# Decoder layers on eight cores: the third quad's projection placed before the first quad's value product, and its squares before that product's copy

## The chip, the cores and the metric

The kernel runs on the 8 cores of one Trainium2 chip, four on each of its two dies. Every core computes one of eight sequences, and no core waits for another. A core has TensorE (PE, its weight loads shown apart as PEld), VectorE (DVE), ScalarE (ACT), GpSimd (POOL) and SyncE (SP, which only issues DMAs); the engines run their own queues in program order and meet at semaphores. The metric is device microseconds (us) of the slowest core, the median of several runs.

## The reference, cut to what matters

Eight attention blocks with linear attention and a cross-attention stage come first. They are not touched. Then six local-attention layers run, each followed by a gated feed-forward:

```python
def attn_layer(x, Wqkv, qs, ksc, Wo):
    q, k, v = split(x @ Wqkv, 3)            # 16 heads of 64, 128 tokens per core
    q = l2norm(q) * qs ; k = l2norm(k) * ksc
    q = q * cos * scale + rotate_half(q) * sin * scale
    k = k * cos / scale + rotate_half(k) * sin / scale
    out = softmax(mask(8 * q @ k.T)) @ v    # window of 32 tokens back
    return out @ Wo

for i in range(6):
    x = attn_layer(shift_tokens(x), ...) + x
    x = ffn_layer(shift_tokens(x), ...) + x
```

## The kernel before

**Tiling.** A core holds its 128 tokens x 128 features in one tile. `xs` is the shifted input of a layer, features on the partitions. The 16 heads are worked as four *quads* of four heads, numbered t = 0 to 3. For a quad, one 128x512 product gives queries and keys of its four heads (`queries_keys`, L425); quad 0 comes as two 128x256 products, keys first (`first_keys` L410, `first_queries` L414). Another 128x512 product per quad (`values`, L435) multiplies `xs` by values and output projection folded into one matrix, `wvo`.

**One quad's way through the engines.** PE writes queries and keys into a PSUM bank. ACT squares them into SBUF (L644 for quad 0, `squares` L649 for the others). DVE sums the squares per head (L908; `norms` L895) and multiplies the bank by the rotary tables in two products (L910 for each half of quad 0; `rotate` L901), whose ends count up the semaphore `ab_ready`. POOL adds the two (`add`, L1051) and guards the sums against zero (L1046). ACT takes a logarithm and an exponential for the inverse norms (`logs` L656, `inverse_norms` L660). POOL scales the keys (`normalise_k`, L1057), PE transposes (`turn_qk`, L445), ACT or DVE copies the result to SBUF (`fetch_qk`, L671 or L933), PE adds the scores to the window mask (`masks` L459, `scores` L468), DVE takes row maxima (`maxima`, L923) and scales them (L926), ACT does the exponentials (`exps`, L679). Later PE transposes the weights and sums over the values (`turn_p`, `weigh`). ACT copies each value product to SBUF (`fetch_v`, L664).

**Buffers.** `queries_keys(l, t)` writes bank (t + 1) % 2, so quad 1 goes to bank 0, and quad 2 to bank 1. Quad 0's keys lie in bank 1, its queries in bank 4. That is why quad 2's product waits for both rotary products of quad 0's keys:

```python
if t == 2:
    pe.wait_ge(*at("ab_ready", "k0", l))
```

The value products of quads 0 and 1 go to banks 6 and 7; they wait for nothing of their own. The squares of quad 2 have a buffer of their own (`sq3[2]`).

**Order of the work.** It is written out by hand: each engine has a function `layer(l)` that lists its steps. An engine that waits in one step holds back every later step. The two functions that the change touches are `layer` under `@block.tensor` (L503) and `layer` under `@block.scalar` (L700). DVE's list for the same stretch is: quad 0's norms and rotation, `rotate(1)`, `norms(1)`, `norms(2)`, `guard(1)`, `rotate(2)`, `maxima(0)`. POOL's is: `add` of quad 0, `normalise_k(0)`, `add(1)`, `guard(2)`, `normalise_k(1)`, `add(2)`.

Of the kernel before, what the change touches and what calls it, by code (L numbers as in the profile page):

```python
# [111 lines left out]
def ln_layer(n):  # L112
    return LN_LOC + 1 + n
# [20 lines left out]
def program(nc, A):  # L134
    ctx = ExitStack()
    with ctx:
# [5 lines left out]
        def sem(name):  # L142
            if name not in sems:
                sems[name] = ctx.enter_context(nc.semaphore(name))
            return sems[name]
# [104 lines left out]
        def by(kind, item):  # L250


            return sem(f"{kind}_{MAKERS[kind][item]}")

        def at(kind, item, l):

            own = [i for i, engine in MAKERS[kind].items() if engine == MAKERS[kind][item]]
            return by(kind, item), (2 if kind == "ab_ready" else 1) * (len(own) * l + own.index(item) + 1)  # L260
# [3 lines left out]
        def _(pe):  # L264
# [152 lines left out]
            def queries_keys(l, t):  # L417

                if t == 1:
                    pe.wait_ge(sem("xa_ready"), l + 1)  # L420
                if t == 2:
                    pe.wait_ge(*at("ab_ready", "k0", l))
                if t == 3:
                    pe.wait_ge(*at("ab_ready", 1, l))
                pe.matmul(ps[(t + 1) % 2][:, :], xs[:, :], w3[l % SLOTS][:, W_QK + 512 * t:W_QK + 512 * t + 512],  # L425
                          start=True, stop=True).then_inc(by("qk_ps", t), 1)

            def values(l, t):


                if t == 2:
                    pe.wait_ge(*at("v_sb", 0, l))
                if t == 3:
                    pe.wait_ge(*at("ab_ready", 2, l))
                pe.matmul(ps[V_BANKS[t]][:, :], xs[:, :], wvo[:, l, 4 * t:4 * t + 4, :].rearrange("p h f -> p (h f)"),  # L435
                          start=True, stop=True).then_inc(by("v_ps", t), 1)
# [69 lines left out]
            def layer(l):  # L506
                w = w3[l % SLOTS]
                pe.wait_ge(sem(f"w3_in{l}"), 16)
                pe.wait_ge(sem("xs_lo"), l + 1)
                pe.wait_ge(sem("xs_hi"), l + 1)  # L510
                first_keys(l)
                first_queries(l)
                queries_keys(l, 1)
                values(l, 0)
                queries_keys(l, 2)
                values(l, 1)
                masks(l, 0)
                turn_qk(l, 0)
                queries_keys(l, 3)
                scores(l, 0)  # L520
                values(l, 2)
                turn_qk(l, 1)
                masks(l, 1)
                scores(l, 1)
                turn_qk(l, 2)
                values(l, 3)
                masks(l, 2)
                scores(l, 2)
                turn_qk(l, 3)
                turn_p(l, 0)  # L530
                masks(l, 3)
                scores(l, 3)
                residual(l)
                turn_p(l, 1)
                pe.wait_ge(*at("pt_sb", 0, l))
                weigh(l, 0)
                turn_p(l, 2)
                pe.wait_ge(*at("pt_sb", 1, l))
                weigh(l, 1)
                turn_p_half(l, 0)  # L540
                turn_p_half(l, 1)
                pe.wait_ge(*at("pt_sb", 2, l))
                weigh(l, 2)
                pe.wait_ge(*at("v_sb", 3, l))
                pe.wait_ge(*at("pt_sb", "3a", l))
                weigh(l, 3, 0, 2, "3a")
                pe.wait_ge(*at("pt_sb", "3b", l))
                weigh(l, 3, 2, 2, "3b")

                keep_clock(FILL_XMS, 4)  # L550
                pe.wait_ge(sem("xms_lo"), l + 1)
                pe.wait_ge(sem("xms_hi"), l + 1)
                pe.transpose(ps[X_BANK][:, 0:D], xms[:, :], ident).then_inc(sem("x_ps"), 1)
                keep_clock(FILL_LN3, 4)
                turn_norm(ln_layer(l))

                last = l == LAYERS - 1
                pe.wait_ge(sem("xmid_ready"), l + 1)
                if last:
                    pe.matmul(ps[0][:, 0:D], xmid[:, :], ident, start=True, stop=False)  # L560
                    pe.matmul(ps[0][:, 0:D], ones_row[:, :], rows[:, R_B2:R_B2 + D], start=False, stop=False)
                else:
                    pe.matmul(ps[0][:, 0:S], ident, xmid[:, :], start=True, stop=False)
                keep_clock(FILL_XNF, X_BANK)
                pe.wait_ge(sem("xnf_ready"), l + 1)
                for half, banks in ((DI, (2, 3, 4)), (0, (6, 7, 5))):
                    for (o, m), b in zip(DI_CHUNKS, banks):
                        pe.matmul(ps[b][0:m, 0:S], w[:, W_G3 + half + o:W_G3 + half + o + m], xnf[:, :],  # L568
                                  start=True, stop=True).then_inc(sem("g3_ps" if half else "a3_ps"), 1)
                keep_clock(FILL_UU, X_BANK)  # L570
                for c, (o, m) in enumerate(DI_CHUNKS):
                    pe.wait_ge(sem("uu_ready"), 3 * l + c + 1)
                    down = w[0:m, W_D3 + D * c:W_D3 + D * c + D]
                    up = uu3[0:m, c, :]
                    mm_ = pe.matmul(ps[0][:, 0:S], up if last else down, down if last else up, start=False, stop=(c == 2))
                mm_.then_inc(sem("f3_ps"), 1)
                if not last:
                    keep_clock(FILL_XS, X_BANK)
# [6 lines left out]
        def _(act):  # L585
# [72 lines left out]
            def inverse_norms(l, t, h, of):  # L658
                act.wait_ge(*at("log", of, l))
                act.activation(inv3[t][:, h], lg3[t][:, h], ACT.Exp, scale=-0.5).then_inc(by("inv", of), 1)  # L660

            def fetch_v(l, t):
                act.wait_ge(*at("v_ps", t, l))
                act.activation(v3[:, 4 * t:4 * t + 4, :], ps[V_BANKS[t]][:, :].rearrange("p (h f) -> p h f", h=4), ACT.Copy)\  # L664
                    .then_inc(by("v_sb", t), 1)
# [35 lines left out]
            def layer(l):  # L701
                every = slice(0, 8)
                first_squares(l, KQ_BANKS[0], K_HEADS, "k0")
                first_squares(l, KQ_BANKS[1], Q_HEADS, "q0")
                logs(l, 0, K_HEADS, "k0")
                squares(l, 1)
                inverse_norms(l, 0, K_HEADS, "k0")
                fetch_v(l, 0)
                logs(l, 0, Q_HEADS, "q0")
                squares(l, 2)  # L710
                inverse_norms(l, 0, Q_HEADS, "q0")
                fetch_v(l, 1)
                fetch_qk(l, 0)
                logs(l, 1, every, 1)
                squares(l, 3)
                inverse_norms(l, 1, every, 1)
                logs(l, 2, every, 2)
                fetch_v(l, 2)
                inverse_norms(l, 2, every, 2)
                fetch_qk(l, 1)  # L720
                exps(l, 0)
                logs(l, 3, every, 3)
                inverse_norms(l, 3, every, 3)
                exps(l, 1)
                fetch_qk(l, 3)
                exps(l, 2)
                exps(l, 3)
                fetch_p(l, 2)
                fetch_v(l, 3)
                fetch_p_half(l, 0)  # L730
                fetch_p_half(l, 1)
                act.wait_ge(*at("av_ps", "3b", l))
                act.activation(xms[0:64, :], ps[0][0:64, 0:S], ACT.Copy).then_inc(sem("xms_lo"), 1)
                act.preload_act_table_set(GELU_SET)
                for c, ((o, m), b) in enumerate(zip(DI_CHUNKS, (2, 3, 4))):
                    act.wait_ge(sem("g3_ps"), 3 * l + c + 1)
                    act.activation(gl3[0:m, c, :], ps[b][0:m, 0:S], ACT.Gelu,
                                   bias=par3[0:m, l, Q_BG + c:Q_BG + c + 1]).then_inc(sem("gl_sb"), 1)
                if l < LAYERS - 1:
                    act.preload_act_table_set(EXP_SET)  # L740
                    act.wait_ge(sem("f3_ps"), l + 1)
                    act.activation(xs[0:64, :], ps[0][0:64, 0:S], ACT.Identity, bias=par3[0:64, l, Q_B2:Q_B2 + 1])\
                        .then_inc(sem("xs_lo"), 1)
# [416 lines left out]
```

## Time and profile before

| | |
|---|---|
| time before, median of 3 runs | 312.95 us (312.84 to 313.05) |
| the profiled execution's own time | 313.03 us |
| span of the profiled core (core 1, the slowest) | 311.2 us |
| spans of the eight cores | 310.2 to 311.2 us |
| PE, DVE, ACT, POOL busy in the span | 90%, 58%, 56%, 25% |
| mean granted TensorE clock, cores 0 to 7 | 0.898 to 0.904 |

The span runs from the first to the last instruction of the core. The profiled execution's time is 1.8 us above the span of its slowest core, and 0.08 us above the median of the runs. PE's busy share says little here, since the kernel fills PE's waits with products of a constant (L274) whose results nobody reads. What bounds a stretch is read from the chain of waits: the work that ended last, followed back from the end, each step to what released it.

### The profile page before, as it was taken

What the parts mean: (1) busy time and instruction counts of PE and PEld (TensorE: products, weight loads), DVE (VectorE), ACT (ScalarE), POOL (GpSimd) and SP (SyncE); (2) the same over time, 40 slices, a digit from 0 to 9 for tenths busy, and PEclk for the clock granted to TensorE, in tenths of its full rate; (3) what the DMA queues carried; (4) which work ended last, traced back from release to release, by engine and by line L of the source; (5) the groups of instructions that cost most, each with busy time, mean ns of one, the idle gap of its engine ahead of it and who ended that gap; (6) DMA issues with size and microseconds to landing.
All of it is one profiled execution on the core that took longest, in us unless ns stands there. A gap on an engine that the chain in (4) does not pass through costs nothing.

```text
span 311.2 us, 4704 instructions; the slowest of 8 cores (310.2 to 311.2 us)
## 1 busy us (share of the span) xinstructions
PE 281.0 (90%) x1640; PEld 183.7 (59%) x1640; DVE 180.4 (58%) x520; ACT 174.6 (56%) x495; POOL 77.6 (25%) x131
## 2 busy tenths in 40 slices
PE   2998887988879888999999999999999999999896
PEld 1565454655657644447765775587549755965574
DVE  2434535335354335698368827883787388647963
ACT  1243432556657531268467846694668467855782
POOL 1010120101201010373035304520551055105510
PEclk9999999999999999888888888888888888888899
DMA  6999950031333000000032004100500050000000
GB/s 116 298 336 367 323 199 2 1 109 35 127 137 135 3 0 0 0 0 3 1 122 86 0 2 155 50 2 1 197 11 0 0 207 0 1 2 0 0 3 8
DMA packets 4633, 23.65 MB, mean 76 GB/s; under 512 B 897, under 2 KB 1793, under 8 KB 3073
## 3 DMA queue, kind: packets, MB, share of 16 engines
q1 hardware_dynamic: 4610, 23.36, 22.1%
q8 instruction: 13, 0.21, 0.3%
q14 instruction: 10, 0.08, 0.1%
HBM read 23.29 MB, written 0.07 MB: 75 GB/s over the span
## 4 chain that ended last, share of the span: by engine, by line
PE 64%; DVE 22%; issue 6%; ACT 4%; POOL 2%; DMA 1%; SPq 0%; POOLq 0%; DVEq 0%
PE ps L274 11%; PE ps L502 7%; PE ps L425 6%; PE ps L468 4%; PE ps L435 4%; PE ps L568 3%; DVE mx L923 3%; PE ps L333 3%; PE ps L483 3%; PE ps L338 2%; DVE wf L901 2%; DVE off L926 2%; PE ps L268 2%; PE ps L445 2%; PE ps L282 2%
## 5 line engine op out<-in xcount | busy, mean ns | idle before, releaser
L274 PE MATMUL ps<-ident_h 128*128 128x512 bf16 x223 | 64.9, 415 | 0.2 <-ACT wvo L593 0.2
L1016 POOL TENSOR_TENSOR ln_r<-mv,minus_half 128x1 f32<-128x1 f32 x25 | 13.8, 553 | 145.3 <-DVE mv L759 145.3
L274 PEld LDWEIGHTS ps<-ident_h 128*128 128x128 bf16 x223 | 21.8, 106 | 20.9 <-issue 8.0
L1051 POOL TENSOR_TENSOR wf<-wf 128x512 f32<-128x512 f32 (+1 forms) x30 | 31.6, 1053 | 5.2 <-DVE wf L910 2.6
L435 PE MATMUL ps<-wvo,xs 128*128 128x512 f32 x48 | 29.6, 702 | 0.0
L502 PE MATMUL ps<-pt,w 128*128 128x128 f32 x192 | 28.6, 305 | 0.0
L502 PEld LDWEIGHTS ps<-pt,w 128*128 128x128 f32 x192 | 26.5, 218 | 0.4
L901 DVE TENSOR_TENSOR wf<-ps,tabs 128x512 f32<-128x512 f32 x36 | 23.0, 678 | 0.0
L923 DVE TENSOR_REDUCE mx<-ps 128x2 f32<-128x256 f32 x48 | 18.0, 417 | 7.8 <-PE ps L468 7.3
L468 PEld LDWEIGHTS ps<-qkt 64*128 64x128 f32 x192 | 14.5, 214 | 12.5 <-ACT qkt L671 9.5
L425 PE MATMUL ps<-w,xs 128*128 128x512 f32 x36 | 21.6, 687 | 0.0
L794 DVE TENSOR_TENSOR yy<-act,ps 128x128 f32<-128x128 f32 x16 | 4.6, 288 | 28.8 <-ACT act L610 21.1
L468 PE MATMUL ps<-qkt 64*128 64x128 f32 x192 | 19.6, 330 | 1.5 <-DVE qkt L933 0.4
L664 ACT ACTIVATE w<-ps 128x512 f32<-128x512 f32 x24 | 14.4, 600 | 11.3 <-PE ps L435 11.3
L607 ACT ACTIVATE hh<-ps,par 128x128 f32<-128x128 f32 x32 | 9.1, 368 | 18.9 <-PE ps L333 18.9
L445 PE MATMUL ps<-cst,wf 128*128 128x128 f32 x96 | 17.1, 308 | 1.6 <-POOL wf L1057 1.6
L268 PE MATMUL ps<-cst,xn 128*128 128x128 f32 x25 | 8.5, 339 | 10.3 <-DVE xn L761 5.6
L1057 POOL TENSOR_TENSOR wf<-wf,inv 128x256 f32<-128x256 f32 x24 | 14.7, 613 | 12.3 <-ACT inv L660 11.8
L445 PEld LDWEIGHTS ps<-cst,wf 128*128 128x128 f32 x96 | 12.2, 153 | 8.0 <-issue 4.0
L268 PEld LDWEIGHTS ps<-cst,xn 128*128 128x128 f32 x25 | 3.5, 141 | 21.5 <-DVE xn L761 16.9
L1046 POOL TENSOR_SCALAR ss<-ss 128x4 f32<-128x4 f32 (+1 forms) x24 | 5.6, 233 | 40.2 <-DVE ss L908 36.0
L599 ACT ACTIVATE ekq<-ps,minus_one 128x128 f32<-128x128 f32 x16 | 5.1, 364 | 17.6 <-PE ps L316 17.6
(189 smaller groups left out, 584.2 us busy)
## 6 DMA issues: line engine op xcount, KB each, us to landing
w<-in_w_dram SPq DMA_DIRECT2D x6, 1557.0 KB, 7.9
wf<-in_wf_dram SPq DMA_DIRECT2D x6, 1024.0 KB, 5.9
w<-in_w_dram SPq DMA_DIRECT2D x7, 768.0 KB, 15.5
w<-in_w_dram SPq DMA_DIRECT2D x1, 576.0 KB, 6.6
qks<-in_qk_scale_dram SPq DMA_DIRECT2D x1, 384.0 KB, 19.8
cst<-in_consts_dram SPq DMA_DIRECT2D x1, 320.0 KB, 7.1
w<-in_w_dram SPq DMA_DIRECT2D x1, 192.0 KB, 4.4
tok<-in_x_dram SPq DMA_DIRECT2D x1, 64.0 KB, 2.0
```

The source lines that it names most:

```text
L268: pe.transpose(ps[5][:, 0:S], xn[:, :], ident).then_inc(sem("xnt_ps"), 1)
L274: pe.matmul(ps[bank][:, :].rearrange("p (h t) -> p h t", h=4), ident_h[:, :], ident_h[:, :].unsqueeze(1).to_broadcast([128, 4, 128]), star ...
L425: pe.matmul(ps[(t + 1) % 2][:, :], xs[:, :], w3[l % SLOTS][:, W_QK + 512 * t:W_QK + 512 * t + 512], start=True, stop=True).then_inc(by("qk ...
L435: pe.matmul(ps[V_BANKS[t]][:, :], xs[:, :], wvo[:, l, 4 * t:4 * t + 4, :].rearrange("p h f -> p (h f)"), start=True, stop=True).then_inc(b ...
L445: m = pe.transpose(ps[2 + t % 2][:, 128 * i:128 * i + 128], a3[t][:, 2 * i:2 * i + 2, :].rearrange("p a e -> p (a e)"), ident)
L468: m = pe.matmul(ps[S_BANKS[t % 2][p]][:, S * j:S * j + S], qkt[t % 2][f, j, :], qkt[t % 2][f, 2 + j, :], start=False, stop=True, skip_grou ...
L502: m = pe.matmul(ps[0][:, 0:S], v3[:, 4 * t + h, :], pt3[t % 2][:, h, :], start=False, stop=(t == QUADS - 1 and h == 3))
L664: act.activation(v3[:, 4 * t:4 * t + 4, :], ps[V_BANKS[t]][:, :].rearrange("p (h f) -> p h f", h=4), ACT.Copy)\
L901: dve.tensor_tensor(dst[t][:, :, :].rearrange("p (c h) e -> p c h e", c=2), bank, tabs[:, l, i, :, :].unsqueeze(2).to_broadcast([128, 2, 4 ...
L923: st.mark(dve.tensor_reduce(mx3[t][:, p, :], scores, AX.X, ALU.max))
L1051: pool.tensor_tensor(a, a, b[:, :, ::-1, :], ALU.add).then_inc(by("added", of), 1)
L1057: pool.tensor_tensor(a3[t][:, K_HEADS, :], a3[t][:, K_HEADS, :], inv3[t][:, K_HEADS].unsqueeze(2).to_broadcast([128, 4, DH]), ALU.mult)\
```

## The change

Two lines move, one on PE and one on ACT, in each of the six layers. No instruction is added or taken away, and DVE, POOL and SP have the same queues as before.

```diff
                 queries_keys(l, 1)
+                queries_keys(l, 2)
                 values(l, 0)
-                queries_keys(l, 2)
                 values(l, 1)
...
                 inverse_norms(l, 0, K_HEADS, "k0")
-                fetch_v(l, 0)
                 logs(l, 0, Q_HEADS, "q0")
                 squares(l, 2)
                 inverse_norms(l, 0, Q_HEADS, "q0")
+                fetch_v(l, 0)
                 fetch_v(l, 1)
```

On PE, at the head of the first layer, before the change (`w3_0` holds the layer's projection weights, `ps0` and `ps1` are PSUM banks 0 and 1, and what a row waits for stands in brackets):

```order
L410 MATMUL ps1<-w3_0,xs 128x256 [waits xs_hi,xs_lo,w3_in0]
L414 MATMUL ps4<-w3_0,xs 128x256
L425 MATMUL ps0<-w3_0,xs 128x512 [waits xa_ready]
L435 MATMUL ps6<-wvo,xs 128x512
L425 MATMUL ps1<-w3_0,xs 128x512 [waits ab_ready_dve]
L435 MATMUL ps7<-wvo,xs 128x512
L459 MATMUL ps4<-winmask_h,ident_h 128x256 [waits ab_ready_dve]
```

The same place with the change:

```order
L410 MATMUL ps1<-w3_0,xs 128x256 [waits xs_hi,xs_lo,w3_in0]
L414 MATMUL ps4<-w3_0,xs 128x256
L425 MATMUL ps0<-w3_0,xs 128x512 [waits xa_ready]
L425 MATMUL ps1<-w3_0,xs 128x512 [waits ab_ready_dve]
L435 MATMUL ps6<-wvo,xs 128x512
L435 MATMUL ps7<-wvo,xs 128x512
L459 MATMUL ps4<-winmask_h,ident_h 128x256 [waits ab_ready_dve]
```

Quad 2's product, which waits for DVE, moved up by one place, so quad 0's value product now stands behind that wait.

On ACT, in the same layer, before (`w` in these rows is the buffer of squares or of values, `lg` and `inv` are logarithms and inverse norms):

```order
L649 ACTIVATE w<-ps 128x512 [waits qk_ps_pe]
L660 ACTIVATE inv_0<-lg_0 128x4 [waits log_act]
L664 ACTIVATE w<-ps 128x512 [waits v_ps_pe]
L656 ACTIVATE lg_0<-ss_0 128x4 [waits guarded_pool]
L649 ACTIVATE w<-ps 128x512 [waits qk_ps_pe]
L660 ACTIVATE inv_0<-lg_0 128x4 [waits log_act]
L664 ACTIVATE w<-ps 128x512 [waits v_ps_pe]
L671 ACTIVATE qkt<-ps 128x512 [waits qkt_ps_pe]
```

And with the change:

```order
L649 ACTIVATE w<-ps 128x512 [waits qk_ps_pe]
L660 ACTIVATE inv_0<-lg_0 128x4 [waits log_act]
L656 ACTIVATE lg_0<-ss_0 128x4 [waits guarded_pool]
L649 ACTIVATE w<-ps 128x512 [waits qk_ps_pe]
L660 ACTIVATE inv_0<-lg_0 128x4 [waits log_act]
L664 ACTIVATE w<-ps 128x512 [waits v_ps_pe] x2
L671 ACTIVATE qkt<-ps 128x512 [waits qkt_ps_pe]
```

Quad 0's value copy moved down by three places, behind the squares of quad 2, and now stands directly before quad 1's value copy.

## Rows read from the trace of the kernel before

**Rows 1.** The page's first part: busy time, share, instructions.

```profile
PE 281.0 (90%) x1640; PEld 183.7 (59%) x1640; DVE 180.4 (58%) x520; ACT 174.6 (56%) x495; POOL 77.6 (25%) x131
```

**Rows 2.** Chain of waits, whole span: start us, us, what (five pieces).

```profile
129.06 0.67 PE ps L410 x2
...
191.45 1.05 PE ps L435 x2
192.50 1.05 PE ps L425 x2
...
198.11 1.07 DVE off L926
...
280.24 0.79 PE ps L410 x2
```

**Rows 3.** Timeline of PE, third layer: start, us, instruction, count, [idle before].

```profile
189.70 0.70 PE L414 MATMUL ps<-w,xs 128*128 128x256 f32 x2
190.23 1.23 PE L425 MATMUL ps<-w,xs 128*128 128x512 f32 x2
191.28 1.23 PE L435 MATMUL ps<-wvo,xs 128*128 128x512 f32 x2
192.33 1.22 PE L425 MATMUL ps<-w,xs 128*128 128x512 f32 x2
...
199.74 0.83 PE L468 MATMUL ps<-qkt 64*128 64x128 f32 x8
```

**Rows 4.** Timeline of PE's weight loads, third layer.

```profile
189.06 0.34 PEld L410 LDWEIGHTS ps<-w,xs 128*128 128x128 f32 x2 [0.57 <-issue]
```

**Rows 5.** Timeline of DVE, third layer.

```profile
190.67 0.75 DVE L910 TENSOR_TENSOR wf<-ps,tabs 128x256 f32<-128x256 f32 x2
...
193.51 1.39 DVE L895 TENSOR_REDUCE ss<-w 128x8 f32<-128x512 f32 x2
...
197.24 0.76 DVE L923 TENSOR_REDUCE mx<-ps 128x2 f32<-128x256 f32 x2 [1.01 <-PE ps L468]
...
200.89 0.74 DVE L923 TENSOR_REDUCE mx<-ps 128x2 f32<-128x256 f32 x2
```

**Rows 6.** Timeline of ACT, third layer.

```profile
193.59 0.60 ACT L649 ACTIVATE w<-ps 128x512 f32<-128x512 f32 x1 [0.36 <-PE ps L425]
...
196.48 0.60 ACT L649 ACTIVATE w<-ps 128x512 f32<-128x512 f32 x1 [0.36 <-PE ps L425]
```

**Rows 7.** Timeline of POOL, third layer.

```profile
197.32 0.61 POOL L1057 TENSOR_TENSOR wf<-wf,inv 128x256 f32<-128x256 f32 x1 [2.09 <-ACT inv L660]
197.89 1.27 POOL L1051 TENSOR_TENSOR wf<-wf 128x512 f32<-128x512 f32 x1
```

**Rows 8.** Timeline of PE, first layer.

```profile
130.85 1.02 PE L435 MATMUL ps<-wvo,xs 128*128 128x512 f32 x2
...
132.57 1.11 PE L435 MATMUL ps<-wvo,xs 128*128 128x512 f32 x2
133.50 0.43 PE L459 MATMUL ps<-winmask_h,ident_h 128*128 128x256 bf16 x2
133.94 0.72 PE L445 MATMUL ps<-cst,wf 128*128 128x128 f32 x4
```

**Rows 9.** Timeline of PE's weight loads, first layer.

```profile
131.47 0.43 PEld L425 LDWEIGHTS ps<-w,xs 128*128 128x128 f32 x2 [0.43 <-DVE wf L910]
```

**Rows 10.** Timeline of DVE, first layer.

```profile
130.68 0.75 DVE L910 TENSOR_TENSOR wf<-ps,tabs 128x256 f32<-128x256 f32 x2
```

**Rows 11.** Timeline of POOL, first layer.

```profile
133.18 0.61 POOL L1057 TENSOR_TENSOR wf<-wf,inv 128x256 f32<-128x256 f32 x1
```

**Rows 12.** Windows: stretch, length, busy of PE, PEld, DVE, ACT, POOL, PEclk.

```profile
120.00:123.60 3.60, 2.57 (x16) 1.69 (x16) 1.73 (x13) 0.94 (x3) 0.00 (x0) 1.00 0.00 0
123.80:127.00 3.20, 3.20 (x8) 0.88 (x7) 2.39 (x15) 0.00 (x0) 1.01 (x1) 0.50 0.00 0
...
133.20:136.00 2.80, 2.80 (x13) 1.27 (x13) 2.80 (x6) 1.81 (x6) 2.03 (x4) 0.81 0.00 0
```

## The prediction

> **What bounds the kernel now.** I read the busy shares first, then the chain of waits, then the timelines of the engines in the third layer, which stands for layers two to six, and in the first, which differs. PE is busy for 90% of the span [rows 1], but fillers are counted in that, so the share proves nothing. The chain does: at the head of a layer it runs through PE's products one after the other, quad 0's value product (1.05 us from 191.45) and quad 2's projection (1.05 us from 192.50) among them [rows 2]. It then goes on to the turning of quad 0, quad 3's projection, the scores, and DVE's maxima. So whatever PE loses there, the layer loses, unless a wait further on hides it. There are six layers, the first beginning at 129.06 and the last at 280.24 [rows 2].
>
> Two waits further on matter. DVE's first maxima come after 1.01 us of idle time, released by the scores on PE [rows 5]; so DVE has time to spare before them. And the scaling of those maxima, an instruction on 4 columns, takes 1.07 us in the chain [rows 2], from 198.11 to 199.18, while POOL's addition for quad 2 runs from 197.89 to 199.16 [rows 7]. The two end together: I read that as DVE held up by POOL's instruction.
>
> **The change part by part.** Nothing is added, so only order and waits cost. No DMA and no step of DVE, POOL or SP moves.
>
> *PE.* Quad 2's projection now follows quad 1's directly, and has to wait for the two rotary products of quad 0's keys, which empty its bank. In the third layer these end at 190.67 + 0.75 = 191.42 [rows 5]. In the first layer the trace has this very wait: the products end at 130.68 + 0.75 = 131.43 [rows 10], and the load of quad 2's weights starts at 131.47, released by them [rows 9]; the lag is 0.04. So in the third layer the load could start at 191.46. The next product on PE started at 191.28 before [rows 3]: PE would stand still where it now runs quad 0's values, which wait for nothing. Before the change the same wait ended 0.87 us ahead of quad 2's product at 192.33 [rows 3] and cost nothing; its cover was that value product, and the cover is gone.
>
> After a real wait the weight load lies open too. The first product of the layer shows it: from its load at 189.06 [rows 4] to the start of the next product at 189.70 pass 0.64, and from there to the following one, of the same size, 0.53 (190.23 less 189.70) [rows 3]. The open load costs 0.11. So quad 2's stream begins at 191.46 + 0.11 = 191.57, and PE is late by 191.57 - 191.28 = **0.29 us**. Both value products then run back to back, and the mask that follows them is late by the same amount. I take this for layers two to six, 5 x 0.29 = 1.45 us; their pattern repeats.
>
> In the first layer PE runs faster, its value product starting at 130.85 [rows 8], while DVE does not, so the wait is longer: 131.47 + 0.11 - 130.85 = 0.73. Part of it is hidden. The two masks end about 133.50 + 0.26 = 133.76 (two at the 0.13 that the turning's products are apart), and the turning starts at 133.94 [rows 8], held by POOL's scaled keys, ready at 133.18 + 0.61 = 133.79 [rows 11]. POOL does not move, so 0.18 of the delay is absorbed. The granted clock fell to 0.81 around 133.1 [rows 12]; quad 1's value product, 0.93 before (132.57 to 133.50 [rows 8]), would run wholly after the fall, at the 1.05 of rows 2, if the fall stays where it is in time: 0.12 more. First layer: 0.73 - 0.18 + 0.12 = **0.67 us**.
>
> Is the delay hidden later? Quad 3's projection, the scores and the maxima follow PE's order. POOL's addition, which holds the scaling, starts after the scaling of quad 1's keys, and POOL sat idle 2.09 us for that, until ACT's inverse norms [rows 7]; these come after ACT's squares of quad 3, which waited 0.36 for PE [rows 6]. So both ways into the scaling of the maxima move with PE, and I take no slack.
>
> *ACT.* The squares of quad 2 can start about 0.75 us earlier: PE's product now ends near 191.57 + 1.23 = 192.8 instead of 192.33 + 1.22 = 193.55, and they started at 193.59 [rows 3, 6]. What this frees is the second of DVE's two sums, which takes its turn right after the first (1.39 for two from 193.51 [rows 5]): at most 0.1 us, and it ends in front of the 1.01 us idle time. Worth nothing. The value copy of quad 0 moves down beside time in which ACT waits for PE; its first reader is the value sum late in the layer, and bank 6 is wanted again only by quad 2's value product, 4 us on. Cost nothing; if that cover went, it would be one copy of 0.60.
>
> *Sum.* 0.67 + 1.45 = 2.12 us. On the profiled execution's own time, 313.03 + 2.12 = 315.15 us; the median of the runs is 0.08 lower, so 312.95 + 2.12, and I say **315.1 us**, 0.7% slower.
>
> *Bounds.* If the open load cost nothing, 0.18 x 5 + (0.62 - 0.18 + 0.12) = 1.46: 314.4. If each product's second weight load lay open as well, another 0.11 six times: 2.78, 315.7. I stay at one open load, since the nearest row, the layer's first product, shows exactly one.
>
> **A rule weighed.** The row shows the load that waits for DVE starting only at 131.47, after its release [rows 9], and 0.11 between a load and the full stream [rows 3, 4]. The Trainium skill, "TensorE: Matmul & The Clock Gate", section "Architectural detail: the array is 16× 32×32, not 1× 128×128", says that PE's queue can pull weight loads ahead of products still running. By that rule, if it reached past the wait, the load would be hidden and the sum would be the lower bound; by the rows it is 2.12.
>
> **The rivals.**
>
> *The load is hidden.* Stall of 0.18 instead of 0.29: 314.4 us. For: loads run ahead of products throughout rows 3 and 4. Against: the semaphore holds the load itself in rows 9.
>
> *The delay stays in the shadow of POOL's addition.* The scaling of the maxima is ready at 198.11 and done at 199.18 [rows 2]. If POOL's addition kept its place in time, scores later by 0.29 would still be in time for 199.18, five layers would lose nothing, and the first would keep at most 0.67: 313.0 to 313.6 us. It decides if POOL's scaling of quad 1's keys does not follow PE. Against: its 2.09 us of idle time end at ACT [rows 7], and ACT's at PE [rows 6].
>
> *The scaling gets ahead of POOL's addition: not slower.* It issues at 198.11, the addition at 197.89, 0.22 ahead [rows 2, 7]. Were the order reversed, the scaling would lose some 0.9 of its 1.07. The next maxima, at 200.89 [rows 5], can come forward only to the end of the second scores, 199.74 + 0.83 = 200.57 [rows 3]: 0.32 back per layer against 0.29 lost, 312.95 + 2.12 - 6 x 0.32 = 313.1 us. If what follows gained the full 0.9, it would be faster, near 309.7. It decides when the addition comes 0.22 later relative to the scores. Against: both follow the same product on PE, so their distance should stay.
> The Trainium skill, "SBUF — State Buffer", section "Who interferes with whom", says that between DVE and GpSimd whichever issues first keeps the shared port for the whole instruction. The ends at 199.16 and 199.18 agree.
>
> *The clock falls.* Before the layers, the granted clock stood at 0.50 (the 1.2 GHz level) in 123.8 to 127.0, and PE had been busy 2.57 of 3.60 us ahead of it [rows 12]. Should the new 0.73 us stop cost one such stretch, half of some 3.4 us is 1.7 more: 316.8 us. Against: it takes far more idle time than 0.73 in those rows.
>
> **How the numbers follow.** Forecast 315.1: 0.73. Hidden load, 314.4: 0.10. Shadow of the addition: 0.07. Scaling first: 0.06, half of it faster. Clock: 0.04. The range 314.2 to 315.9 takes the forecast with both bounds and a little for the first layer's terms, and leaves out 0.17. A difference of 0.2%, 0.6 us, is about what a measurement can tell from none. Faster 0.03; within 0.2%, 0.07 + 0.03 = 0.10; slower 0.73 + 0.10 + 0.04 = 0.87.
>
> **What would show it.** In the changed profile, quad 2's weight load (L425) should stand released by DVE's L910 in all six layers, not in one; the value product of the third layer should start some 1.34 us (1.05 + 0.29) later after quad 1's than before; ACT's second L649 should come earlier, but DVE's maxima still be released by PE after over 1 us; the layer should take 0.3 us longer from start to start; the scaling of the maxima should still take 1.07. The prediction is wrong if layers are not longer although that wait is there, or if the scaling takes 0.2.

## The result and the profile after

The changed kernel takes 303.26 us (median of four runs, 302.81 to 303.41), beside 313.0 for the kernel before in the same session (312.84 to 313.31): a ratio of 0.9685, 95% interval 0.9669 to 0.9702. It is 3.1% faster where 0.7% slower was forecast, and far outside the range. In two later sessions the ratio came out as 0.9680 and 0.9686.

The wait that the prediction priced is there and has about the size that it was given. What paid for it about five times over is the clock of PE. The span line of the page after, and its row of the granted clock over 40 slices (tenths of full speed, 9 is 90% or more):

```profile
span 301.4 us, 4704 instructions; the slowest of 8 cores (300.2 to 301.4 us)
...
PEclk9999999999999999799999999999999999999999
```

The same row on the page before:

```profile
PEclk9999999999999999888888888888888888888899
```

In the row of before, the eights begin in slice 17 and end in slice 38: most of the layers ran below full clock. After has no such stretch. The one slice with a 7 lies ahead of the layers, like the stretch at 0.50 in [rows 12]; it is there in two of the eight cores. The windows, cut at the same times, put numbers on it. Columns: stretch, length, busy time of PE, PEld, DVE, ACT and POOL with counts, granted clock, DMA share and GB/s. First the kernel before (core 1, the slowest):

```profile
127.20:133.00 5.80, 5.32 (x18) 2.62 (x16) 3.59 (x11) 2.78 (x9) 2.20 (x5) 1.00 0.00 0
133.20:292.00 158.80, 154.56 (x829) 101.85 (x827) 109.98 (x267) 105.72 (x337) 54.89 (x83) 0.81 0.11 41
292.20:311.00 18.80, 15.88 (x115) 11.82 (x113) 10.58 (x31) 10.86 (x38) 3.48 (x4) 1.00 0.02 5
```

and the changed kernel (core 7, the slowest):

```profile
127.20:133.00 5.80, 4.87 (x17) 2.27 (x15) 3.55 (x12) 2.10 (x8) 1.94 (x5) 1.00 0.00 0
133.20:292.00 158.80, 144.77 (x904) 94.23 (x903) 118.20 (x289) 114.93 (x371) 58.03 (x86) 1.00 0.11 41
292.20:301.40 9.20, 6.67 (x43) 4.46 (x41) 3.05 (x10) 2.43 (x5) 0.57 (x1) 0.99 0.03 9
```

Before, the granted clock stood at 0.81 of the 2.4 GHz level for 158.8 us and was 1.00 on either side. In the middle stretch, PE issues 904 products after against 829 before and is busy 9.8 us less. All eight cores of the profiled execution before fell like this, between 132.6 and 133.9 us, for 159.05 to 159.41 us each; after, none did.

**Where the time came from.** The chain of waits gives the layers' starts (start us, us, what):

```profile
129.32 0.68 PE ps L410 x2
157.82 0.68 PE ps L410 x2
186.17 0.68 PE ps L410 x2
214.50 0.68 PE ps L410 x2
...
271.17 0.68 PE ps L410 x2
```

The first layer takes 28.50 us against 29.66 before (-1.16); layers two to five 28.33 to 28.35 against 30.37 to 30.40 (-8.17 in all); the last stretch, from the sixth layer's start to the end of the span, 30.2 against 31.0 (-0.7 before rounding; [rows 2] has its start before). The sum is about -10.1; the layers begin 0.26 later, and the spans differ by 9.8.

Two opposite effects are in this, and the runs of the kernel before show them apart. In 17 of its 60 runs beside the experiments, one or two of the four pairs of cores (0 and 1, 2 and 3, and so on) kept the full clock; the run's time stayed as it was, since it is that of the slowest core. The spans of those 38 cores have a median of 298.2 us (297.3 to 299.4), those of the 442 cores that fell 310.5. The changed kernel's cores, all at full clock, have 300.85 (300.5 in the two later sessions). So **the clock gives 12.3 us, and the change itself costs 2.3 to 2.65 of them**. Where a ratio stands with an interval below, it leaves out runs that stand over 1.5% above the fastest of their kernel or have one die over 1% longer than the other at a lower clock; the text gives such runs beside it.

**The wait itself.** Timeline of PE after, first layer and third layer (start, us, instruction, count, idle time before with its releaser):

```profile
130.26 1.02 PE L425 MATMUL ps<-w,xs 128*128 128x512 f32 x2
131.74 1.12 PE L425 MATMUL ps<-w,xs 128*128 128x512 f32 x2 [0.46 <-DVE wf L910]
132.70 1.88 PE L435 MATMUL ps<-wvo,xs 128*128 128x512 f32 x4
...
187.11 1.02 PE L425 MATMUL ps<-w,xs 128*128 128x512 f32 x2
188.43 1.12 PE L425 MATMUL ps<-w,xs 128*128 128x512 f32 x2 [0.30 <-DVE wf L910]
189.39 1.88 PE L435 MATMUL ps<-wvo,xs 128*128 128x512 f32 x4
```

Products of 512 columns that run one behind the other at full clock start 0.86 apart (131.71 and 132.57, the starts of quad 2's projection and the product after it in the first layer before). After, two such distances take 189.39 - 187.11 = 2.28 instead of 1.72 in the third layer, a pause of **0.56 us**, and 132.70 - 130.26 = 2.44 in the first, a pause of **0.72**. The open weight load is in both: from the start of quad 2's projection to the product after it pass 0.96 (188.43 to 189.39) instead of 0.86. What the loads of L425 waited for, over the whole program (durations in ns: least, median, most; then the releaser with the idle time in us and the number of waits):

```profile
L425 PEld LDWEIGHTS ps<-w,xs x36: 186/190/192, 130.0 to 276.8; 128*128 128x128 f32 x36
its engine sat idle before it (us, times) until:
  DVE wf L910: 6.9, 6
```

Six times, once a layer, as forecast. The chain of the third layer after now runs through that release, which it did not before [rows 2]:

```profile
187.71 0.67 DVE wf L910 x2
188.38 0.04 issue
188.43 1.12 PE ps L425 x2
189.55 1.72 PE ps L435 x4
...
193.48 0.77 DVE mx L923 x2
...
194.34 1.17 DVE off L926
```

### The profile page after: what moved, and what is told of

Read it like the earlier page. It is cut to its first block, busy times and chain, and to the rows that moved or that the text cites. A ratio compares the mean times of both kernels' runs of the same rounds, so it can differ in the third digit from the quotient of the medians.

```text
span 301.4 us, 4704 instructions; the slowest of 8 cores (300.2 to 301.4 us)
## 1 busy us (share of the span) xinstructions
PE 261.2 (87%) x1640; PEld 168.3 (56%) x1640; DVE 180.6 (60%) x520; ACT 174.5 (58%) x495; POOL 77.5 (26%) x131
## 4 chain that ended last, share of the span: by engine, by line
PE 51%; DVE 27%; ACT 9%; issue 7%; POOL 3%; DMA 2%; SPq 0%; POOLq 0%; DVEq 0%; ACTq 0%
PE ps L274 7%; PE ps L502 6%; PE ps L425 4%; PE ps L468 4%; PE ps L435 3%; DVE mx L923 3%; PE ps L333 3%; PE ps L483 3%; DVE off L926 3%; PE ps L338 3%; PE ps L268 2%; POOL ln_r L1016 2%; DVE wf L901 2%; ACT L740 2%; PE ps L282 2%
## 5 line engine op out<-in xcount | busy, mean ns | idle before, releaser
L274 PE MATMUL ps<-ident_h 128*128 128x512 bf16 x223 | 61.5, 398 | 0.2 <-ACT wvo L593 0.2
L502 PE MATMUL ps<-pt,w 128*128 128x128 f32 x192 | 25.0, 278 | 0.0
L435 PE MATMUL ps<-wvo,xs 128*128 128x512 f32 x48 | 24.2, 606 | 0.0
L502 PEld LDWEIGHTS ps<-pt,w 128*128 128x128 f32 x192 | 22.8, 192 | 0.7
L425 PE MATMUL ps<-w,xs 128*128 128x512 f32 x36 | 19.0, 610 | 2.0 <-DVE wf L910 2.0
L468 PE MATMUL ps<-qkt 64*128 64x128 f32 x192 | 17.2, 297 | 3.6 <-DVE qkt L933 2.7
L468 PEld LDWEIGHTS ps<-qkt 64*128 64x128 f32 x192 | 12.6, 186 | 13.2 <-ACT qkt L671 8.8
L445 PE MATMUL ps<-cst,wf 128*128 128x128 f32 x96 | 15.2, 281 | 4.2 <-POOL wf L1057 4.2
L445 PEld LDWEIGHTS ps<-cst,wf 128*128 128x128 f32 x96 | 10.3, 141 | 10.0 <-issue 5.1
```

Of the source, the lines that this page charges most:

```text
L274: pe.matmul(ps[bank][:, :].rearrange("p (h t) -> p h t", h=4), ident_h[:, :], ident_h[:, :].unsqueeze(1).to_broadcast([128, 4, 128]), star ...
L445: m = pe.transpose(ps[2 + t % 2][:, 128 * i:128 * i + 128], a3[t][:, 2 * i:2 * i + 2, :].rearrange("p a e -> p (a e)"), ident)
L468: m = pe.matmul(ps[S_BANKS[t % 2][p]][:, S * j:S * j + S], qkt[t % 2][f, j, :], qkt[t % 2][f, 2 + j, :], start=False, stop=True, skip_grou ...
L502: m = pe.matmul(ps[0][:, 0:S], v3[:, 4 * t + h, :], pt3[t % 2][:, h, :], start=False, stop=(t == QUADS - 1 and h == 3))
```

## The experiments

Theory after the result: the pause in PE keeps the granted clock at 1.00. Its rivals: the new order of products does it, or ACT's earlier squares, or the changed kernel met a quieter chip. "Fallen pairs" below are pairs of cores with a mean granted clock under 0.95 in a run, out of four per run. Edits are against the kernel before unless the text says otherwise; those that begin with "the change" are against the changed kernel.

**One part at a time.** Only PE's half of the change:

```diff
                 queries_keys(l, 1)
+                queries_keys(l, 2)
                 values(l, 0)
-                queries_keys(l, 2)
```

> Only the PE move; ACT keeps its old order. Pause theory (the pause that the new wait puts into PE at each layer's head keeps the granted clock from falling to 0.81): granted clock 1.00 through the layers, 303.3 us, within 0.6. Squares theory (the earlier squares on ACT make the gain, or make the clock stay): clock falls around 133 us as before, 313 us or up to 315.

Measured: 302.83 us (302.81 to 303.30), ratio 0.9693 [0.9671, 0.9715], 0 of 16 pairs fallen.

Only ACT's half:

```diff
-                fetch_v(l, 0)
                 logs(l, 0, Q_HEADS, "q0")
                 squares(l, 2)
                 inverse_norms(l, 0, Q_HEADS, "q0")
+                fetch_v(l, 0)
```

> Only the ACT move; PE keeps its old order, so there is no pause. Pause theory: clock falls to 0.81 around 133 us, 313.0 us within 0.3. Squares theory: clock 1.00, or at least 2 us faster than before.

Measured: 312.82 us (312.45 to 313.29), 1.0002 [0.9992, 1.0012], 46 of 48 pairs fallen. ACT's half does nothing.

The old order of products on both engines, with the wait alone put where the change has it:

```diff
                 queries_keys(l, 1)
+                pe.wait_ge(*at("ab_ready", "k0", l))
                 values(l, 0)
```

> Both engines in the old order, but quad 0's value product waits for the rotary products of quad 0's keys, as quad 2's projection does in the change: the pause without the change of order. Pause theory: clock 1.00, 303.3 us within 0.6. Order theory (the order of the products behind the pause matters): clock falls, 313.0 + 2.1 = 315.1 us.

Measured: 302.96 us (302.78 to 302.99), 0.9691 [0.9672, 0.9710], 0 of 16 pairs fallen. PE, first layer, quad 1's projection and quad 0's values:

```profile
129.92 1.02 PE L425 MATMUL ps<-w,xs 128*128 128x512 f32 x2
131.40 1.12 PE L435 MATMUL ps<-wvo,xs 128*128 128x512 f32 x2 [0.46 <-DVE wf L911]
```

They start 1.48 us apart, as quad 1's and quad 2's projections do in the change (130.26 and 131.74). (L911 is L910 of before; the wait added a line.) The order of the products is not needed: **the wait alone gives the whole effect**. All three ran on one chip, with the kernel before falling in 48 of 52 pairs between them; a quieter chip is excluded.

**Filling the pause.** If it is standing still that counts, work in the gap should bring the fall back. The change, with a real product of 320 columns (the layer's input by quad 1's weights; its result goes to bank 2, which the turning of quad 0 overwrites):

```diff
                 queries_keys(l, 1)
+                pe.matmul(ps[2][:, 0:320], xs[:, :], w[:, W_QK + 512:W_QK + 832],
+                          start=True, stop=True)
                 queries_keys(l, 2)
```

> The change, with the pause filled by a product of the same kind whose result nobody reads (320 columns of the layer's input by its projection weights, into a free bank). Pause theory: no pause, so the clock falls to 0.81 near 133 us; there the product takes 0.66 us (1.05 x 320/512), so 313.0 + 6 x 0.66 = 317 us. Order theory: clock stays at 1.00 and the product fits into the 0.57 us pause, 303.3 us.

Measured: 303.05 us once, and 316.41 to 316.80 five times; 8 of 24 pairs fell. The product lies in the gap of the first layer (core 5; quad 2's projection follows at 130.94, again 1.48 us behind quad 1's at 129.46):

```profile
130.32 0.70 PE L514 MATMUL ps<-w,xs 128*128 128x320 f32 x2
```

The cores of the profiled run (span, mean granted clock):

```profile
core 3: 300.6 us, clock 1.000
core 4: 313.7 us, clock 0.905
core 5: 314.6 us, clock 0.905
core 6: 300.1 us, clock 0.994
core 7: 300.8 us, clock 1.000
```

The same program on the same chip at the same time runs both ways, and it is a pair of cores that falls: 4 and 5 did, 6 and 7 of the same die did not. Windows of core 5, around the fall at 133.0 us and after its end:

```profile
130.50:132.90 2.40, 2.40 (x7) 1.02 (x7) 2.40 (x7) 1.66 (x6) 1.90 (x5) 1.00 0.00 0
133.20:160.00 26.80, 26.07 (x154) 18.21 (x153) 17.34 (x43) 17.94 (x57) 7.64 (x11) 0.81 0.00 1
292.40:300.00 7.60, 6.15 (x50) 4.07 (x48) 7.22 (x16) 6.29 (x25) 4.51 (x7) 1.00 0.00 0
```

The fall is the one of before again, 0.81 from the first layer and 1.00 at the end. So the filled gap brings it back, though not in every pair.

The change, with three fillers on constants in the gap (`keep_clock` multiplies the identity by itself; the call's first number is how many):

```diff
                 queries_keys(l, 1)
+                keep_clock(3, 2)
                 queries_keys(l, 2)
```

> The change, with the pause filled by three of the kernel's own fillers (identity in bf16 by identity, into a free bank). If any work of PE in the pause brings the fall back: clock 0.81 from near 133 us, three fillers of 0.26 us per layer, 313.0 + 6 x 0.79 = 317.7 us. If what PE computes counts: clock 1.00, fillers of 0.215 us fill 0.65 of a 0.57 us pause, 303.3 + 6 x 0.08 = 303.7 us.

Measured: 303.52 us (303.14 to 303.57), 0.9697 [0.9682, 0.9711], 0 of 16 pairs fallen, a layer 28.43 us against 28.35 for the change. The first layer's gap, from quad 1's projection at 130.16 to quad 2's at 131.66:

```profile
131.02 0.81 PE L274 MATMUL ps<-ident_h 128*128 128x512 bf16 x3
```

PE has work in the gap and the clock stays. So "PE must stand still" is too narrow: what PE does in the gap matters. The two fills differ in their data and also in their number type (f32 and bf16), and they ran on two chips, so these runs alone don't show which property of the work counts. (Chip: before fell in 48 of 52 pairs beside e4 and in 32 of 32 beside e5.) The Trainium skill, "TensorE: Matmul & The Clock Gate", section "Part 1: The HAM clock gate (the "warmup" mystery)", describes a peak-current limiter that takes a die to 13/16 of the clock once three of its cores run dense products, and that operands of all zeros or all ones do not set off. The level agrees (13/16 is 0.8125; the windows show 0.81). The fill that kept the clock, an identity, is mostly zeros, which points the same way, but no run here has all zeros or all ones. By that page of the Trainium skill the whole die falls and stays there as long as the load lasts; here it was single pairs of cores (4 and 5, not 6 and 7), for a stretch that ended with the load still on (1.00 again in 292.40 to 300.00).

**Which pause does it.** The change in the first layer alone, the old order in the others:

```diff
                 queries_keys(l, 1)
-                values(l, 0)
-                queries_keys(l, 2)
+                if l == 0:
+                    queries_keys(l, 2)
+                    values(l, 0)
+                else:
+                    values(l, 0)
+                    queries_keys(l, 2)
```

with `fetch_v(l, 0)` on ACT moved under the same condition.

> The change in the first layer alone. Once theory (the fall belongs to the first layer, behind the long run of fillers ahead of it; once past it, the clock stays): clock 1.00 to the end and five pauses of 0.57 us less, 303.3 - 2.9 = 300.4 us. Every-layer theory (each head without a pause can bring the fall): clock 0.81 from about 163 us to the end, 312 us within 1.

and once more on another chip:

> The change in the first layer alone, again: it gave 300.7 us twice and 312.6 us twice, with one pair of cores at 0.90 in the slower ones. If a pause in the first layer decides the fall for all later layers, most runs 300.7 us; the fall, where it comes, begins in the first layer, near 133 us. If later layers bring it, it begins past 156 us, behind the head of the second layer or a later one.

Measured: 300.61 and 300.75 us with no pair fallen, 312.56 and 312.60 with one; then 300.63 to 301.31 four times, 316.98 once with two. Of nine runs six kept the clock in every core, and against before these six give 0.9609 [0.9589, 0.9628] and 0.9622 [0.9609, 0.9636]. In the chain of the first one its later layers, in the old order at full clock, take

```profile
185.22 0.68 PE ps L410 x2
213.16 0.68 PE ps L410 x2
```

27.94 us. Against 30.37 before (second layer), at the lower clock, **the clock is worth 2.43 a layer**; against 28.35 with the change, **the pause costs 0.41**.

The reverse, the change in layers two to six only (`if l > 0`):

> The change in layers two to six alone; the first layer keeps its old order. Pause theory: clock falls near 133 us for the same 159 us as before, and each later layer pays the pause at that clock, 0.29 us by the prediction's term: 313.0 + 1.45 = 314.5 us. If the pauses bring the clock back earlier: below 313. If the first layer did not matter: clock 1.00, 303 us.

Measured: 314.06 us (313.94 to 314.45), 1.0041 [1.0026, 1.0055], 20 of 20 pairs fallen. The later layers' pauses come after the fall and end nothing. Layers with the change at 0.81:

```profile
188.87 0.78 PE ps L410 x2
219.55 0.78 PE ps L410 x2
```

30.68 us against 30.37 to 30.40: the pause costs about 0.3 there.

**How long, and where.** The old order with half the wait: PE waits ahead of quad 0's values for the first of the two rotary products only.

```diff
                 queries_keys(l, 1)
+                rotated, n = at("ab_ready", "k0", l)
+                pe.wait_ge(rotated, n - 1)
                 values(l, 0)
```

> Old order on both engines; quad 0's value product waits for the first of the two rotary products of quad 0's keys, so PE pauses about 0.24 us per layer at the full clock (0.39 in the first layer) instead of 0.57 (0.73). If that pause is enough to keep the clock: 1.00 and, since 0.17 of each pause hides in front of the turning of quad 0, 300.9 us. If not: clock 0.81 from near 133 us, where the wait is over before it is reached (191.04 against 191.28 in the trace of before), so 313.0 us.

with the change itself beside it on the same chip:

> The change itself once more, on the chip of these runs: if the pause keeps the clock on every chip, 303.3 us in every run and no pair of cores below 0.99. If it only makes the fall rarer, some pairs of cores show 0.90 and those runs take about 315 us (312.9 + 6 pauses of 0.31 us).

and the half wait again on another chip:

> The half wait again, on the chip of these runs: 300.6 us in every run and no pair of cores below 0.99, if its pauses of 0.24 us are enough on every chip; runs near 313 us with a pair at 0.90 if they only make the fall rarer.

Measured: half wait 300.61 us (300.36 to 300.78), 0.9614 [0.9600, 0.9627], 0 of 16 pairs; the change 302.66 (302.55 to 302.73), 0.9680 [0.9666, 0.9693], 0 of 16; the half wait again 300.49 to 301.09 four times (0.9607 [0.9593, 0.9621]), but 312.41 and 313.57 with one pair fallen each. PE of the half wait, third layer:

```profile
185.48 1.02 PE L425 MATMUL ps<-w,xs 128*128 128x512 f32 x2
186.47 1.13 PE L435 MATMUL ps<-wvo,xs 128*128 128x512 f32 x2
187.43 1.02 PE L425 MATMUL ps<-w,xs 128*128 128x512 f32 x2
```

Its pause is 187.43 - 185.48 - 1.72 = 0.23 us. Its layers take 28.01 us, 0.07 above the old order at full clock where the change takes 0.41. It gives more than the change, but not in every run.

The full wait in the first layer and the half one in the others:

```diff
                 queries_keys(l, 1)
+                rotated, n = at("ab_ready", "k0", l)
+                pe.wait_ge(rotated, n if l == 0 else n - 1)
                 values(l, 0)
```

> Old order; the full wait before quad 0's values in the first layer (0.73 us), the half wait in the others (0.24 us). If the first layer decides and small pauses do for the rest: clock 1.00, 301.2 us in every run. If the later layers need the full pause: some pairs of cores at 0.90, those runs 312.6 us.

Measured: 300.79 to 301.33 us five times, 318.45 once with two pairs fallen; 0.9631 [0.9617, 0.9645] without that run. Six runs don't show it surer or less sure than the half wait. The run with the fall says little of the layers' heads besides: one of its pairs had a mean of 0.86 over some 316 us, which at 0.81 is a stretch of about 240 us (an estimate), more than the 188 us from the first layer's start to the end, so its low clock began ahead of the layers. The same holds for one pair in the run of 316.98 us of e10 and in the one of 313.57 us of e13. Without these three runs the clock was lost in 2 of 8 runs with the change in the first layer alone, in 1 of 9 with the half wait, in 0 of 5 with the two mixed, and in 0 of 24 with the full wait in every layer (the change, e1, e3, e5). The counts are too small to say which of the first three is surer.

A pause one product earlier: PE waits ahead of quad 1's projection for ACT's squares of quad 0's keys.

```diff
                 first_queries(l)
+                pe.wait_ge(sem("k0_sq_sb"), l + 1)
                 queries_keys(l, 1)
```

> Old order on both engines; quad 1's projection waits for ACT's squares of quad 0's keys, which puts a pause of about 0.31 us (0.37 in the first layer) one product earlier in the head, with both 512-column value and projection products back to back behind it. If a pause anywhere in the head does: clock 1.00, 0.17 of each pause hidden, 300.1 + 6 x 0.14 = 301 us. If the place counts (the run of products behind quad 1's projection must be broken): clock 0.81 from near 133 us, about 313 us.

Measured: 314.03 us (313.79 to 314.17), 1.0039 [1.0024, 1.0053], 21 of 24 pairs fallen. PE, first layer:

```profile
129.26 0.59 PE L414 MATMUL ps<-w,xs 128*128 128x256 f32 x2
129.96 1.12 PE L425 MATMUL ps<-w,xs 128*128 128x512 f32 x2
130.92 1.02 PE L435 MATMUL ps<-wvo,xs 128*128 128x512 f32 x2
131.78 1.02 PE L425 MATMUL ps<-w,xs 128*128 128x512 f32 x2
```

The first two stand 0.70 apart instead of the 0.44 of before's first layer (129.56 to 130.00), and the next two 0.96 instead of 0.86: a pause of 0.36, against 0.39 for the half wait in its first layer (129.29 to 131.40, less 1.72). Of like size, it loses the clock: four products of 512 columns run without a break behind it. The place counts.

A break two large products later, with no added wait: quad 1's values go behind the first scores.

```diff
                 queries_keys(l, 2)
-                values(l, 1)
                 masks(l, 0)
                 turn_qk(l, 0)
                 queries_keys(l, 3)
                 scores(l, 0)
+                values(l, 1)
```

with `fetch_v(l, 1)` on ACT moved in front of `fetch_v(l, 2)`.

> Old order, no added wait, but quad 1's value product goes behind the scores of quad 0 (on ACT its copy goes beside quad 2's). The run at the head then ends after quad 2's projection, and PE waits some 0.7 us for POOL's scaled keys before the turning. If the unbroken run of four 512-column products brings the fall: clock 1.00, near 300 us. If it takes a stop behind quad 1's projection: clock 0.81 from near 133 us, 312 to 313 us.

and the same with the half wait of above:

> The late value product and the half wait together: the run is broken twice. Clock 1.00 in every run, near 300 us, and no run near 313 us. If the half wait is no more than chance, some runs near 313 us again.

beside the change once more:

> The change once more, on the chip of these runs: 302.6 to 303.4 us in every run, no pair of cores below 0.99; if its full pause also only makes the fall rarer, a run near 315 us with a pair at 0.90.

Measured: late value 312.25 us (median of twelve, 311.48 to 321.17), 1.0027 [0.9961, 1.0093], 36 of 48 pairs fallen; with the half wait 300.46 (300.40 to 300.77), 0.9610 [0.9591, 0.9629], 0 of 20; the change 302.90 (302.72 to 303.23), 0.9686 [0.9667, 0.9705], 0 of 16. PE of the late value, first layer:

```profile
129.72 1.02 PE L425 MATMUL ps<-w,xs 128*128 128x512 f32 x2
130.57 1.02 PE L435 MATMUL ps<-wvo,xs 128*128 128x512 f32 x2
131.43 1.02 PE L425 MATMUL ps<-w,xs 128*128 128x512 f32 x2
132.29 0.38 PE L459 MATMUL ps<-winmask_h,ident_h 128*128 128x256 bf16 x2
133.66 0.72 PE L445 MATMUL ps<-cst,wf 128*128 128x128 f32 x4 [0.98 <-POOL wf L1057]
```

Three products of 512 columns behind one another, then almost a microsecond of idle time after the mask, and most pairs still fall. The trace shows when the fall comes: on this core (core 5) the granted clock fell at 132.78, when PE had just begun to stand still behind the mask (132.67), and in all eight cores of the profiled run it fell inside this idle time. That fits a fall that comes some time after the work that brings it, so that a break here is too late; no run shows that this is the reason. Together with the half wait it makes a kernel 2.4 us below the change in the same session, about as fast as the half wait alone in its own (300.61); its layers two to five take 27.95 to 28.05 us, nearly the length of the old order at full clock. Five runs without a fall are few beside the half wait's two in ten, so whether the late value makes the clock surer stays open.

## Why the prediction was wrong, point by point

*The step that failed* is the one sentence on the clock in the first layer's sum: the granted clock "fell to 0.81 around 133.1 ... if the fall stays where it is in time". I took the fall for a thing that happens at a time and asked only which products stand behind it. It hangs on what PE runs just before, and the change breaks that run. The 0.12 us for a slower value product behind the fall was worked out from the fall and did not come. Each layer's forecast, and the rest of the argument, used durations from the stretch at 0.81 as if the changed kernel had to run there. The runs put -12.3 us in its place (298.2 against 310.5, kernel before with and without the fall), and e3 shows the wait alone as the cause.

*The rivals* did not have it. The one on the clock looked the other way: a further fall to 0.50 for too long a stop. It did not come: the granted clock was 1.00 in 127.20 to 133.00 of the changed kernel, with the stop in it. Its reason against was misread, though: the idle time in [rows 12] is 1.03 us (3.60 less 2.57), not far more than 0.73. What spoke for the right one was in the rows. The clock was 1.00 in the six microseconds up to the fall, while PE was busy for 5.32 of 5.80 us, and the fall came [rows 12] some 4 us into the first layer's products. All eight cores of the profile fell within 1.3 us of each other at that place. A change at that very place should have raised the question whether the fall still comes, with a rival of some 12 us on the faster side.

*The new wait*: right. The load of L425 is released by L910 in all six layers, and is not hidden: it starts at 188.43 after the release at 188.38. The Trainium skill, "TensorE: Matmul & The Clock Gate", section "Architectural detail: the array is 16× 32×32, not 1× 128×128", says that PE's queue can pull weight loads ahead of products still running; here that did not reach past the semaphore.

*Its size*: right at the clock that I assumed. In e7, layers at 0.81 got about 0.3 longer where the sum had 0.29, and the whole kernel 1.15 (314.06 less 312.91) where five such waits make 1.45. The open load, 0.11 in the sum, was 0.10 at full clock. At full clock the pause is 0.56, since PE is sooner at the wait while DVE's products take as long as before (0.74 and 0.75), and it costs 0.41 a layer. The first layer's head, at full clock in both kernels, has 0.72 of pause against 0.73 forecast; the 0.18 taken off for POOL can't be read from a layer whose clock changed too.

*No slack further on*: right at 0.81, where the layer grew by the pause (about 0.3 against 0.29). At full clock some 0.15 of 0.56 was hidden (0.41 came through). DVE's idle time before the maxima, 1.01 in [rows 5], is 0.27 after, so the sign "still after over 1 us" failed: DVE is nearer to setting the layer. The timeline of DVE and POOL in the third layer after:

```profile
193.48 0.76 DVE L923 TENSOR_REDUCE mx<-ps 128x2 f32<-128x256 f32 x2 [0.27 <-PE ps L468]
194.34 1.17 DVE L926 SCALAR_TENSOR_TENSOR off<-mx,inv 128x4 f32<-128x4 f32 x1
...
194.23 1.26 POOL L1051 TENSOR_TENSOR wf<-wf 128x512 f32<-128x512 f32 x1
```

*The scaling behind POOL's addition*: right. It takes 1.17 us (1.07 forecast) and ends at 195.51, the addition at 195.49, as they ended together before [rows 2, 7].

*The value product* came 189.39 - 187.11 = 2.28 after quad 1's instead of 1.05 [rows 3], 1.23 later where 1.34 was forecast; the difference is the clock again.

*ACT's half worth nothing*: right, 1.0002 in e2. ACT's second L649 did come earlier: 3.42 us after the start of the third layer (189.59 less 186.17), before 4.50 (193.59 in [rows 6] less 189.09).

*The layer 0.3 longer*: wrong in sign, 28.33 us against 30.40 in the third, and right with the clock held down (e7).

## What to carry to other kernels

Before a wait or a pause is priced, look at the granted clock around it. Where it falls in every core at the same place of the program, the fall is an effect of the program, and a change at that place can end it or bring it on; every duration read behind the fall then hangs on it. In this kernel a pause of 0.2 to 0.6 us between large products (0.4 to 0.7 in the first layer) was worth 12 us, while the same work done without a break cost a lower clock for half of the run. After a change near such a place, compare the granted clocks of all cores first, and the terms of the sum only at like clocks.

## What the runs showed of the hardware

- The fall is to 0.81, and in each profiled kernel that showed it (before, e2, e4, e7, e12, e14) it began in the first layer, at about 133 to 135 us, and lasted 159 to 162 us; then the clock was 1.00 again while the layers were still running.
- It goes by pairs of cores. In the profile before, the fall's length was the same within each pair; in e4 cores 4 and 5 fell and their die's others did not. The kernel before fell in 221 of 240 pairs beside the experiments, and in none of its 60 runs did all pairs keep the clock. The change, e1, e3 and e5 fell in 0 of 96.
- What it hung on: a real f32 product in the gap brought the fall back in 8 of 24 pairs, constant bf16 ones did in 0 of 16. The full pause behind quad 1's projection kept the clock in all 80 pairs (the change, e1, e3), the half one in 38 of 40. One of like size ahead of it (e12) did not, nor did a longer one two large products later (e14).
- The fall can begin while PE stands still: in e14 it did in all eight cores, 0.1 to 0.9 us after the mask's end.
- Not settled: by what rule the chip decides; whether the data or the number type of the two fills made the difference; why the pause in the first layer alone lost the clock in e6, though that layer is the change's own; where the fall begins in the runs of e6, e10, e11 and e13 that had one, as no trace shows one of them; and what takes the clock down ahead of the layers, as it must have been in single pairs in e10, e11, e13, e14 and one run of before (means of 0.82 to 0.88, where one stretch of some 160 us gives 0.90). One pair in e13, at 0.96, had a shorter stretch and is not counted as fallen.
